# Attention pass of a graph network: one comparison for both row fields per half of the nodes

## The edit

The tile `ohT` had its dimensions in the order field, half, place; it now has half, field, place. With both fields of a half one behind the other, one comparison covers them. A step makes two comparisons of 2 x 896 elements in place of four of 896 (2 x 512 and 512 in the last step of a block). The readers on TensorE swap the two indices.

```diff
-                            for f in range(2):
-                                for half in range(2):
-                                    ins = dve.tensor_scalar(ohT[s % 2][:, f, half, 0:m * P], rows[s % 4][:, f, 0:m * P], iota_p1[:, half:half + 1], None, ALU.is_equal)
+                            for half in range(2):
+                                ins = dve.tensor_scalar(ohT[s % 2][:, half, :, 0:m * P], rows[s % 4][:, :, 0:m * P], iota_p1[:, half:half + 1], None, ALU.is_equal)
                             ins.then_inc(S["ohT"], 1)
...
-                                            ins = pe.matmul(ps[:, bank + s % 2, c * W65:(c + 1) * W65], ohT[s % 2][:, f, half, c * P:(c + 1) * P], rows_of[:, half, k, :],
+                                            ins = pe.matmul(ps[:, bank + s % 2, c * W65:(c + 1) * W65], ohT[s % 2][:, half, f, c * P:(c + 1) * P], rows_of[:, half, k, :],
...
-                                    ins = pe.transpose(turned(0, HALVES)[:, c, half * P:(half + 1) * P], ohT[s % 2][:, 0, half, c * P:(c + 1) * P], ident_b[:])
+                                    ins = pe.transpose(turned(0, HALVES)[:, c, half * P:(half + 1) * P], ohT[s % 2][:, half, 0, c * P:(c + 1) * P], ident_b[:])
```

More of the change, by code:

```diff
@@ L1628, in pe_flip @@
                                     for half in range(2):
-                                        ins = pe.transpose(turned(1, m - HALVES)[:, c - HALVES, half * P:(half + 1) * P], ohT[s % 2][:, 0, half, c * P:(c + 1) * P], ident_b[:])
+                                        ins = pe.transpose(turned(1, m - HALVES)[:, c - HALVES, half * P:(half + 1) * P], ohT[s % 2][:, half, 0, c * P:(c + 1) * P], ident_b[:])
                                 ins.then_inc(S["flip1"], 1)
```

## What the kernel has to compute

```python
Wh = h @ W + b
sc = softplus(deg_coeff[0] * deg_v + deg_coeff[1])
Wr, Wc = Wh[row], Wh[col]                      # row = src, col = dst
sim = sum(Wr * Wc) / maximum(norm(Wr) * norm(Wc), EPS)
base = adj_v * sc * (row != col)
prop_pos = segment_sum((base * relu(sim))[:, None] * Wc, row)
prop_neg = segment_sum((base * -relu(-sim))[:, None] * Wc, row)
out = scale * (c[0] * prop_pos + c[1] * prop_neg + c[2] * Wh)
```

## Baseline

| | |
|---|---|
| median of three runs | 10362.1 us |
| lowest and highest run | 10341.73, 10376.41 us |
| span of the profiled execution, first to last instruction | 9217.4 us |
| its own time | the page gives none beside the span |
| attention pass, first one-hot to last gather | 2861.7 to 4779.8 us of the span |
| busy in the whole span: TensorE, VectorE, ScalarE, GpSimd | 77%, 71%, 34%, 49% |

### One profiled run, no edit

One profiled execution on the slowest core, in us unless ns is written; L12 is line 12 of the kernel. 1 busy time (PEld: TensorE's weight loads), 2 busy tenths in 40 slices (PEclk: granted clock), 3 DMA queues, 4 the chain that ended last, 5 costly groups with the idle time before them and its releaser, 6 DMA issues. The chain is left out here.

```text
span 9217.4 us, 249498 instructions
## 1 busy us (share of the span) xinstructions
PE 7101.9 (77%) x84292; PEld 6261.9 (68%) x84292; DVE 6545.3 (71%) x18880; ACT 3179.6 (34%) x6051; POOL 4540.8 (49%) x3929
## 2 busy tenths in 40 slices
PE   6577566666666999999977999799975666666666
PEld 6344566666666888898876888688864555555555
DVE  3899444444435999999986888488864777777775
ACT  1000111111123666666654666366631111111111
POOL 1788777777710000000003666166633777777774
PEclk9676788888857999999997999699975665555665
DMA  5412333333303323322322334133422222222221
GB/s 62 58 42 43 95 100 103 100 101 102 100 21 93 93 93 92 93 93 93 92 70 80 102 102 102 54 101 102 103 61 38 51 49 51 50 50 51 51 51 41
DMA packets 718460, 697.33 MB, mean 76 GB/s; under 512 B 394630, under 2 KB 523494, under 8 KB 717864
## 3 DMA queue, kind: packets, MB, share of 16 engines
q1 hardware_dynamic: 590488, 539.53, 21.5%
q0 software_dynamic: 125776, 150.49, 8.7%
q10 hardware_dynamic: 1728, 0.25, 0.0%
HBM read 639.21 MB, written 50.66 MB: 75 GB/s over the span
## 5 line engine op out<-in xcount | busy, mean ns | idle before, releaser
L805 POOL DMA_INDIRECT soft_G<-soft,soft_idx x1568 | 1599.2, 1020 | 540.7 <-issue 475.6
L805 POOL DMA_INDIRECT msg_G<-msg_src,msg_idx x1176 | 1229.9, 1046 | 364.4 <-issue 353.2
L1765 POOL DMA_INDIRECT sage_chunk_rows<-sage_rows,chunk_src x672 | 1026.5, 1528 | 756.8 <-PE ps L1800 435.4
L669 POOL MEMSET acc<- 96x1280 f32 x30 | 34.4, 1162 | 2570.4 <-POOLq L2192 2260.9
L1809 ACT ACTIVATE sage_G<-ps 128x384 bf16<-128x384 f32 (+1 forms) x2100 | 1018.0, 485 | 682.4 <-PE ps L1820 677.8
L1820 PE MATMUL ps<-T,sage_ohT 128*128 128x192 bf16 x8232 | 1041.8, 248 | 29.4 <-DVE sage_ohT L1732 28.1
L1612 PE MATMUL ps<-att_far,att_ohT 128*128 128x65 bf16 x15582 | 925.9, 194 | 172.0 <-DVE att_ohT L1551 112.4
L1738 DVE TENSOR_SCALAR sage_ohd<-iota,sage_cols 128x256 bf16<-128x256 bf16 x4116 | 917.2, 284 | 198.8 <-PE ps L1832 195.3
L1832 PE MATMUL ps<-sage_G,sage_ohd 128*128 128x192 bf16 x8232 | 1020.1, 245 | 1.9 <-issue 1.9
L1612 PE MATMUL ps<-acc,att_ohT 128*128 128x65 bf16 x15582 | 921.2, 194 | 0.0
L1933 PE MATMUL ps<-ident,soft_G 128*128 128x128 f32 x1568 | 379.4, 422 | 694.1 <-DMA soft_G<-soft,soft_idx 694.1
(11 more groups left out here) (463 smaller groups left out, 14793.0 us busy)
## 6 DMA issues: line engine op xcount, KB each, us to landing
sage_rows<-srow SPq DMA_DIRECT2D x336, 320.0 KB, 3.4
acc<-pair_rows SPq DMA_DIRECT2D x196, 448.0 KB
att_rows<-pair_rows SPq DMA_DIRECT2D x147, 448.0 KB, 3.8
msg_edge<-edge_attr SPq DMA_DIRECT2D x196, 256.0 KB
msg_row<-dst_rows SPq DMA_DIRECT2D x196, 256.0 KB
soft_row<-dst_rows SPq DMA_DIRECT2D x196, 256.0 KB
soft_G<-soft,soft_idx POOLq DMA_INDIRECT x1568
sage_rows<-srow SPq DMA_DIRECT2D x84, 288.0 KB
```

Source lines behind the costliest of these rows:

```text
L669: done(pool.memset(acc[0:TOP, nodes], 0.0), "zeroed")
L805: eng.indirect_dma_start(B["G"][h][:, j, :], None, src_table, bass.IndirectOffsetOnAxis(ap=B["idx"][h][:, j:j + 1], axis=0)).then_inc(gath ...
L1765: pool.indirect_dma_start(chunk_rows[n % 2][:, j, :], None, sage_rows, bass.IndirectOffsetOnAxis(ap=chunk_src[:, n, j:j + 1], axis=0)).the ...
```

## Forecast, written ahead of the run

VectorE's queue was taken to bound the attention pass. Merging comparisons saves 101.1 us and a new wait gives back 28.1, so 73.0 off the 10362.1 us median makes 10289.1 us; range 10232 to 10330.

## On the chip

The kernel now needs 0.6% less time.

The changed kernel takes 10292.43 us (median of five runs, 10268.2 to 10299.67) against 10345.53 us (median of five, 10341.73 to 10376.41): a ratio of 0.994, with a 95% interval of 0.9924 to 0.9957. Timed again later beside the kernel before on one chip, it took 10315.49 us against 10396.29, a ratio of 0.9924 (0.9911 to 0.9938). Both are faster by more than 0.3%.

The account below looks back on a forecast made before the run.

Parts of the forecast that it names:

- The bound: Attention pass: VectorE's own queue sets the pace; TensorE and ScalarE wait for it, TensorE 109.4 us for the one-hots.
- the 73 that the prediction named as a sign: TensorE's wait for the one-hots of line 1551 should fall by about 73 us.
- The price of a comparison: Line 1551: 0.13 us fixed plus 0.00026 us an element; 1792 elements hold 0.596 us, saving 0.258 a step, 101.1 in all.
- What went back: Line 1536 in each block's step 4 waits for ScalarE's 1518, behind copy 1495: 0.573 us a block, 28.1 us in all.
- the lateness of the gather in the first kind of block: TensorE's gather of step 3 comes 0.28 us after its one-hots, 0.22 more than before, in one of two alternating kinds.
- The sum: Whole kernel: 101.1 us saved less 28.1 given back leaves 73.0 us, so 10362.1 becomes 10289.1 us.
- all other stretches as they were: Sign: outside the attention pass nothing moves, while the pass gets some 73 us shorter.
- The 1144.7 us: Part of the 10362.1 us median above the profile's span of 9217.4 us, taken as unchanged.
- Nothing goes back: Rival: VectorE's saving of 101.1 us in the attention pass arrives whole, 10261 us; chance 0.14.
- TensorE and ScalarE keep the pace: Rival: 1536 waits at three places of a block, 84 us go back, 17 remain, 10345 us; chance 0.10.
- The smaller fixed part: Rival: each comparison left out at line 1551 gives back only 0.08 us, 10313 us; chance 0.06.
- The lost rate: Rival: two-field comparisons at line 1551 run at half rate, 0.71 us more a step, 10642 us; chance 0.06.

Follow-up runs that it names:

- the second profile of before: The unedited kernel before, profiled once more: 10397.75 us, span 10396.0 us, attention pass 1917.6 us.
- the halved comparisons: Kernel before with each comparison cut in two, eight of 448 elements a step: 10571.6 us against 10373.2, ratio 1.0192.
- the high piece first: Changed kernel with ScalarE's high piece (1518) moved ahead of the copy of gathered rows (1495) in its list: 10287.82 us, ratio 0.9906.
- a move that is worth nothing before: Kernel before with ScalarE's 1518 moved ahead of the copy (1495) in its list: 10399.26 us, ratio 1.0006, pass 1913.9 us.

## Afterwards

### Why the prediction was right

**The bound.** Right. TensorE's wait for the one-hots fell (109.4 to 53.2 us, by 56 and not by the 73 that the prediction named as a sign), VectorE's own work made the gain, and with its last wait taken away the pass fell again while TensorE's work stayed the same.

**The price of a comparison.** Right to the third digit: predicted 0.596 us of the queue and 0.68 us of duration; the median from start to the next operation is 0.596 and the mean duration 0.681 to 0.682. The Trainium skill's rule, named in the prediction (the page "VectorE: DVE Perf Modes", section on the errata of SBUF-source operations), would make it 0.53 by my estimate. No length here agrees with that rule: the fixed part is 0.13 us, about twice the rule's. The same section says of its rule that it comes out too low, and gives a measured term of about 150 cycles for a copy of 2048 elements. By my estimate that is 0.16 us of an instruction's duration, where the durations here leave 0.21.

**What went back.** Right in its mechanism, a little too large. The prediction had 0.573 us a block before 1536 in step 4. The medians over 22 iterations are 0.843 and 1.227 us from the last comparison to 1536 in the two kinds of block, where 0.596 is the unhindered value: waits of 0.247 and 0.631 (0.438 and 0.708 by the prediction's terms), mean 0.439. A second, smaller wait that the prediction did not have comes in step 2 (0.066 and 0.050, for the high piece of the short step). Together 0.497 us a block, 24.4 us in 49 blocks, against 28.1; removing it gave 25 to 26. The term that was off is the lateness of the gather in the first kind of block: predicted 0.28, measured 0.098 us (0.55 and 0.481 in the second kind). There step 2 takes 5.26 us and not the 5.10 that I worked out, through that second wait and some 0.1 us of VectorE's own between its small operations (8.8 us went to 11.4 in the row of line 1585), and so TensorE catches up further.

**The sum.** 101.1 - 28.1 = 73.0 us predicted; the pass gave 74 to 77. The time of 10289.1 lies 3 us from the first median of 10292.43, and that closeness is partly luck: the kernel before came out at 10345.53 and not 10362.1, so the first comparison shows 53 us and the later one 81, with 73 between them. Outside the pass the profiled executions from the second profile of before on took between 8447 and 8484 us, in no order that follows the changes (8478 before, 8452 and 8477 in the changed kernel). So "all other stretches as they were" holds only to some 30 us, and a single time says less than the pass. The 1144.7 us that the prediction took to lie around the span come of the odd first profile. The sum does not hang on them, since it takes 73.0 from the median.

**The rivals.** "Nothing goes back" fell with the wait of 19.6 us and with the run that removed it. "TensorE and ScalarE keep the pace" fell, though it is closer to right in one point: the wait has two places in a block and not one. The smaller fixed part fell with the halved comparisons and with the 101 to 102 us that the high piece first brought out. The lost rate fell with 0.68 us for 1792 elements and 0.48 for two runs of 512.

### What to carry to other kernels

Price an instruction by the time from its start to the next start, at two lengths or more, and not by its duration: the line through them gives the part that merging saves. When the engine that sets the pace gets quicker, look for the operation on another engine whose slack is smallest, and see what it stands behind in that engine's list; a move that is worth nothing before (1.0006) can be worth 25 us after. Of all versions here the changed kernel with the high piece first has the shortest pass, 1815.4 us, and the lowest time, 0.9906 of before.

### What the runs showed that I had not expected

GpSimd beside VectorE is not free even where it has been idle all along: its subtraction of 1.2 us lengthened VectorE's comparisons from 0.68 to 0.88 and 0.94 us in the mean. The Trainium skill, on the page "SBUF — State Buffer", section "Who interferes with whom", says that a VectorE operation in a two-port mode and a GpSimd operation shut each other out: the one issued first keeps the shared ports for its whole instruction. The trace agrees. From 3300 to 4800 us the 234 full comparisons that met none of GpSimd's operations took at most 0.684 us, and those that met one took up to 1.547. GpSimd's operation took 1.04 us (median) where it met no comparison, and 1.23 where it met one.

Less TensorE work made the pass longer. With a third of the gather gone, TensorE stood still for 2.23 and 1.34 us at the loop's start, waiting for nothing that the profile shows, and the granted clock went to 0.51 behind it, where the changed kernel shows 1.00 from 3300 us to the end of its pass. Its waits of this kind (line 1640, "issue") come to 87.2 us in 1720, against 3.6 in the changed kernel, the longest 0.2. The trace's DMA records point at the instructions themselves. Before each of the 41 stops of more than 0.9 us, a packet of 16 KB on queue q8, whose kind is "instruction", starts 0.4 to 1.6 us before TensorE stops, and TensorE goes on 1.3 to 1.9 us after that packet has landed. That the stop is a wait for instructions is a reading of these times and not shown: a loop with the same work in another number of instructions was not tried.
